# Decoder layer with routed experts: blank rows moved behind each expert's records, the last waits moved to SyncE, and low parts multiplied last

## The chip, the cores and the metric

The kernel runs on one core of one Trainium2 chip. The metric is the device time of one execution in microseconds (us), the median of three runs.

## What is computed

One pre-norm decoder layer in fp32 on x of 32 batches x 128 tokens x 128 features, with a context of 32 x 128 x 96.

```
x = x + attn(layernorm(x))
    h = x Wh + bh;  q = sigmoid(x Wq + bq);  k = sigmoid(x Wk + bk);  v = x Wv + bv     (16 heads of 8)
    num = q (k^T v);  den = q . sum(k);  out = relu((layernorm(num / den) * (h + beta)) Wo + bo)
x = x + cross(layernorm(x), ctx)          (16 heads of 64, softmax over 128 keys, q from x, k and v from ctx)
x = x + ffn(layernorm(x))
    logits = x gate_w;  expert = argmax;  score = sigmoid(max)                          (8 experts)
    ffn = swiglu(x; shared weights) + swiglu(x * score; weights of the expert)          (inner width 256)
```

## The kernel before

**Engines and order.** One block holds a hand-written program for each of five engines: PE (matmuls), DVE, ACT, POOL and SP, which issues the loads. Each loop runs over beats (n, b): n is a batch, from FIRST = -7 to 31, b one of four quarters of a batch's heads. Four batches form a group g, of eight. At each beat tables name which steps of self-attention (`s1`), of the second norm and of the FFN (`ffn`) an engine issues between the pieces of cross-attention (`make_qk`, `make_v`, `scores`, `turn_probs` at L1342, `prob_v`, `out_product`). Engines meet at semaphores alone; the 8 PSUM banks are handed on in rings: `claim(ring, name)` waits until the tenant before has been emptied, `ring.freed(name)` is the wait for that.

**Products.** A product of precision is three passes over one bank (`product3`, L1213): high weights on high data, high on low, low on high. The high part of transposed data is ACT's rounded copy out of PSUM; the low part is DVE's subtraction of that copy from the same bank: L718 for the normed x, L791 for x1 after self-attention, L786 for the context, L805 for the FFN's h. With the low part done, the bank of the transposes is free. PE waits for this (`r1.freed((g, 0))` ahead of "project first pair", `r1.freed((g, 12 or 13))` ahead of the first q or k piece, `ring.freed((g, "h"))` ahead of the logits, L1286, although these read ACT's copy alone). `scores(m, j)` (L1332) waits for q pieces 2 and 3 of its pair of batches before its first half. `stay_awake(count)` (L1400) issues warm-up passes on the identity, whose result nobody reads: 22 at the start, 7 ahead of the first projections.

**Routing.** For each group POOL scatters records to the DRAM tensor `routed` (L581): row by row, 257 fp32 words (1028 bytes) with the normed token, the shared part and the token's number. Each of 8 experts has a region of REGION = 4224 rows, a ninth area holds 128 blank rows. A blank row has zeros and a token number from 4096 on, so that its output is dropped by a bounds check. Before, the first 128 rows of each region are blank too: SP writes all nine blocks early (L478, semaphore `blank_in`), and records start at row 128 of a region. `next_row` holds, per expert, the row behind its last record.

**Tables.** DVE counts records on one partition and works out which tile of 128 rows belongs to which expert, in small entries, each followed by a wait for itself (`entry`, semaphore `table`). `first_table` and `fill_first_table` (L929 to L945) run after seven groups and give 21 full tiles (ROUND1). `second_table` runs after the eighth and gives 18 tiles (ROUND2) for the rest. Before, the second round is aligned to the end of a region: its first tile of an expert may reach back over rows that the first round has done, or over the blank rows in front; two entries of `count_tiles` (L905, L907) work out that start, `first`, and the distance between neighbours, `stride`.

**Expert tiles.** SP loads the routed weights in three DMAs that all add to `wr_in`: gate (L493), up (L494) and, once two batches ahead of the end no longer need the buffer of kT, down (L497). Then it loads tiles in order, one DMA of 128 rows each at a row read from the table (`load_tile`, L500 to L506), 15 buffers in a ring. ACT copies a tile's gate and up weights (L1177), PE turns it and multiplies (L1458, L1469, L1486), ACT and DVE do the SwiGLU and the residual (L1029), POOL writes rows to the output by token number (L659, semaphore `out_in`). ACT and PE both wait for all three weight loads ahead of tile 0:

```
act.wait_ge(wr_in, 16 * 3)          # ACT, ahead of copy_weights(0), L1177
pe.wait_ge(wr_in, 16 * 3)           # PE, ahead of the loop over tiles
```

The last batch's output product (at j = 1) and the last group's FFN steps (PE_TAIL, POOL_TAIL) are issued from inside the loop over tiles. Before, POOL's writes 4 to 21 each wait for an earlier write (`written`), and write 21 for all of the first round; at the end POOL waits for the last 15 writes.

Of the kernel before, what the change touches and what calls it, by code (L numbers as in the profile page):

```python
# [14 lines left out]
P = 128  # L15
# [40 lines left out]
def decoder_layer(nc, x, ctx_in, Wh, bh, Wq, bq, Wk, bk, Wv, bv, beta, ln_w, ln_b, Wo, bo,  # L56
# [9 lines left out]
    GB = 4  # L66
# [13 lines left out]

    TILES = ROUND1 + ROUND2
# [4 lines left out]
    with ctx:  # L86
# [91 lines left out]
        blank = sb("blank", [P, ROW])  # L178
        region = sb("region", [1, E])
# [102 lines left out]
        blank_in = sem("blank_rows_written")  # L282
        rec_in = [sem(f"tile_landed_{i}") for i in range(RING)]
# [145 lines left out]
        TABLE_1, TABLE_2 = 14, 27  # L429
# [14 lines left out]
        def _(sp):  # L444
# [32 lines left out]
            for e in range(E + 1):  # L477
                sp.dma_start(routed[e * REGION:e * REGION + P, :], blank[:]).then_inc(blank_in, 16)  # L478
# [16 lines left out]

            sp.wait_ge(s_ready, 4 * (B - 2))
# [14 lines left out]
            sp.wait_ge(blank_in, 16 * (E + 1))  # L511
# [8 lines left out]
            for j in range(ROUND1, TILES):  # L520
                load_tile(j)


        @block.gpsimd
        def _(pool):
# [36 lines left out]
            def ffn(g, step):  # L562
# [12 lines left out]
                if step.startswith("scatter"):  # L575
                    pool.wait_ge(rows_in, g + 1)
# [40 lines left out]
            nc.gpsimd.iota(next_row[:], [[REGION, E]], base=P, **ramp).then_inc(consts, 1)  # L617
# [4 lines left out]
            nc.gpsimd.iota(region[:], [[REGION, E]], base=P, **ramp).then_inc(consts, 1)  # L622
# [25 lines left out]
            def written(j):  # L648
# [21 lines left out]
            for j in range(TILES - RING, TILES):  # L670
                pool.wait_ge(out_in[j % RING], 16 * (j // RING + 1))
# [3 lines left out]
        def _(dve):  # L675
# [221 lines left out]
            def count_tiles(tiles, compare):  # L897
# [31 lines left out]
            def first_table():  # L929

                nc.vector.tensor_copy(first[:, 0:E], region[:])
# [6 lines left out]
            def fill_first_table():  # L938
# [5 lines left out]
                                                     op0=ALU.mult, op1=ALU.add))  # L944
                assert entries[0] == TABLE_1  # L945
# [260 lines left out]
        def _(pe):  # L1206
# [10 lines left out]

            def turned(ring, g, u, src, wide=D):
                ps = claim(ring, (g, u))
                for b in range(GB):  # L1220
                    last = pe.transpose(ps[0:wide, b * S:(b + 1) * S], src[:, b, 0:wide], ident[:])  # L1221
                last.then_inc(ring.ready, 1)

            def s1(g, step):
# [3 lines left out]
                if step in ("project first pair", "project second pair"):  # L1228
                    pe.wait_ge(*r1.freed((g, 0)))
                    for u in ((1, 2) if step == "project first pair" else (3, 4)):  # L1230
# [44 lines left out]
            def ffn(g, step):  # L1275
# [41 lines left out]
            def scores(m, j):  # L1317

                pair, cols = m // 2, slice((m % 2) * S, (m % 2) * S + S)
                if j == 0 and m % 2 == 0:  # L1320

                    pe.wait_ge(*r1.freed(("q", pair, 2)))
                    pe.wait_ge(*r1.freed(("q", pair, 3)))
                    if m == 0:
# [43 lines left out]
            def make_qk(part, pair, i):  # L1368
                ps = claim(r1, (part, pair, i))
                g = pair // 2  # L1370
                cols = slice((pair % 2) * 2 * S, (pair % 2) * 2 * S + 2 * S)
                if i == 0:
# [3 lines left out]
                for c in range(2):  # L1376
# [148 lines left out]
```

## Time and profile before

| what | value |
|---|---|
| median of three runs | 613.53 us (613.31 to 613.81) |
| the profiled execution | 613.61 us, span 611.15 us |
| mean granted clock of PE | 0.99 of full speed |
| PE busy | 575.6 us (94%) |
| PE's weight loads | 528.0 us (86%) |
| DVE busy | 430.1 us (70%) |
| ACT busy | 432.4 us (71%) |
| POOL busy | 312.7 us (51%) |

The span runs from the first to the last record of the trace; the execution's own time lies 2.5 us above it. PE is busy nearly all the time up to the last twentieth of the span, where POOL's output writes go on. Two kinds of view are used below. In the timelines a row is "start us, duration us, engine, line, operation, out<-in", with the idle time before it and what ended that in brackets. In the table by windows a row gives a stretch of time, its length, the busy time of PE, PEld, DVE, ACT and POOL in it (with the number of instructions), the granted clock, the mean busy share of the DMA engines and the GB/s they moved.

### The profile page before, as it was taken

The page shows a single profiled execution, that of the slowest core. Times are in us where ns is not written, and L with a number is a line of the kernel's source. Part 1 is how long each engine was busy: PE and PEld are TensorE (multiplying, and loading weights), DVE is VectorE, ACT ScalarE, POOL GpSimd, SP SyncE. Part 2 cuts the span into 40 slices and gives each one's busy share as a digit, 9 for nine tenths or more (in the row PEclk, how much of TensorE's full clock was granted, in tenths as well). Part 3 has the DMA queues.
Part 4 walks back from the last instruction along what each step waited for, and adds up shares of the span by engine and source line. Part 5 has one row for each costly group of instructions (what it writes and reads, how often), then busy time and mean ns, then how long its engine had stood idle before and what let it go on. Part 6 is the DMA issues. An engine that isn't in the chain of part 4 may idle for free.

```text
span 611.1 us, 15124 instructions
## 1 busy us (share of the span) xinstructions
PE 575.6 (94%) x5467; PEld 528.0 (86%) x5467; DVE 430.1 (70%) x1185; ACT 432.4 (71%) x1514; POOL 312.7 (51%) x331
## 2 busy tenths in 40 slices
PE   7887999999999999999999999999999999899991
PEld 7776998998999889989998889989898987789991
DVE  3868666878685858776876686777756568588771
ACT  2559778677877777677867686768777876666870
POOL 3635653375237643675347525754563436346673
PEclk8999999999999999999999999999999999999997
DMA  7440000000010000010000000000310201232520
GB/s 166 102 93 14 18 2 1 20 14 2 1 29 13 27 2 14 19 38 1 14 19 30 8 14 2 27 10 3 129 37 10 70 3 53 87 107 87 167 85 13
DMA packets 24953, 23.68 MB, mean 39 GB/s; under 512 B 6976, under 2 KB 22464, under 8 KB 24880
## 3 DMA queue, kind: packets, MB, share of 16 engines
q1 hardware_dynamic: 21520, 15.96, 9.9%
q0 software_dynamic: 2784, 6.50, 3.1%
q8 instruction: 44, 0.72, 0.5%
q10 hardware_dynamic: 576, 0.26, 0.4%
q14 instruction: 29, 0.24, 0.1%
HBM read 15.03 MB, written 7.95 MB: 38 GB/s over the span
## 4 chain that ended last, share of the span: by engine, by line
PE 64%; ACT 16%; DVE 11%; issue 3%; POOL 3%; DMA 1%; ACTq 0%; POOLq 0%; DVEq 0%
PE bank L1214 8%; PE bank L1332 8%; PE bank L1364 8%; PE bank L1353 7%; PE bank L1342 7%; PE bank L1216 7%; PE bank L1215 7%; ACT prob L1088 7%; PE bank L1469 3%; PE bank L1221 2%; PE bank L1486 2%; PE bank L1313 2%; ACT probT L1094 2%; POOL out_dram L659 1%; ACT L1059 1%
## 5 line engine op out<-in xcount | busy, mean ns | idle before, releaser
L1088 ACT ACTIVATE prob<-bank,mneg 128x128 f32<-128x128 f32 x512 | 183.4, 388 | 63.4 <-DVE mneg L857 63.3
L589 POOL TENSOR_TENSOR prob<-prob,rden 128x512 f32<-128x512 f32 x128 | 131.1, 1045 | 104.1 <-DVE rden L864 103.9
L1088 ACT ACTIVATION_READ_ACCUMULATOR prob<-bank,mneg 128x1 f32 x512 | 115.8, 226 | 0.0
L1094 ACT COPY probT<-bank 128x512 f32<-128x512 f32 x128 | 78.0, 609 | 19.2 <-PE bank L1342 18.5
L857 DVE TENSOR_REDUCE mneg<-bank 128x4 f32<-128x512 f32 x128 | 83.2, 671 | 2.5 <-PE bank L1332 2.5
L1342 PE MATMUL bank<-ident,prob 128*128 128x128 f32 x512 | 78.6, 276 | 3.4 <-POOL prob L589 2.0
L528 POOL TENSOR_TENSOR rstd<-var_eps,neg_half 128x4 f32<-128x4 f32 x24 | 24.7, 1030 | 98.4 <-DVE var_eps L691 98.4
L1342 PEld LDWEIGHTS bank<-ident,prob 128*128 128x128 f32 x512 | 59.6, 142 | 10.5 <-ACT probT L1094 3.1
L1332 PE MATMUL bank<-kT,qT 64*128 64x128 f32 x1024 | 66.2, 279 | 0.7 <-ACT prob L1088 0.4
L1332 PEld LDWEIGHTS bank<-kT,qT 64*128 64x128 f32 x1024 | 59.9, 187 | 6.7 <-issue 2.9
L1364 PE MATMUL bank<-xwo,oT 128*128 128x128 f32 x512 | 63.7, 277 | 0.5 <-ACT oT L1098 0.5
L874 DVE COPY V<-bank 128x512 f32<-128x512 f32 x62 | 42.8, 690 | 29.7 <-PE bank L1216 28.4
L1353 PE MATMUL bank<-probT,V 128*64 128x128 f32 x1024 | 63.0, 276 | 0.0
L1364 PEld LDWEIGHTS bank<-xwo,oT 128*128 128x128 f32 x512 | 59.8, 192 | 2.9 <-ACT qT L1108 1.2
L1353 PEld LDWEIGHTS bank<-probT,V 128*64 128x64 f32 x1024 | 55.2, 137 | 4.0 <-issue 0.3
L659 POOL DMA_INDIRECT out_dram<-probT,prob x39 | 38.4, 985 | 24.9 <-DVE probT L1029 16.9
L1214 PE MATMUL bank<-xn2T_hi,xwq_hi 128*128 128x256 f32 x128 | 39.3, 307 | 2.4 <-issue 1.5
L1469 PE MATMUL bank<-oT,qT 128*128 128x128 f32 x312 | 41.1, 275 | 0.0
L1214 PE MATMUL bank<-ctxT_hi,xwk_hi 96*128 96x256 f32 x128 | 39.2, 306 | 0.4 <-DVE ctxT_lo L786 0.4
L1469 PEld LDWEIGHTS bank<-oT,qT 128*128 128x128 f32 x312 | 38.0, 192 | 0.2
L581 POOL DMA_INDIRECT routed<-record,row_i x32 | 32.6, 1020 | 8.0 <-issue 5.4
L1098 ACT COPY oT<-bank 128x512 f32<-128x512 f32 x64 | 35.6, 601 | 1.2 <-PE bank L1353 0.3
(196 smaller groups left out, 1359.7 us busy)
## 6 DMA issues: line engine op xcount, KB each, us to landing
prob<-routed SPq DMA_DIRECT2D x39, 128.5 KB, 2.2
s_work<-in_x_dram SPq DMA_DIRECT2D x8, 256.0 KB, 2.8
ctx_nat<-in_ctx_dram SPq DMA_DIRECT2D x8, 192.0 KB, 2.6
routed<-blank SPq DMA_DIRECT2D x9, 128.5 KB, 3.5
s_work<-in_L_ffn_rt_gate_dram SPq DMA_DIRECT2D x1, 1024.0 KB, 5.5
s_work<-in_L_ffn_rt_up_dram SPq DMA_DIRECT2D x1, 1024.0 KB, 9.5
out_dram<-probT,prob POOLq DMA_INDIRECT x39, 2.5
prob<-in_L_xattn_Wq_dram SPq DMA_DIRECT2D x1, 512.0 KB, 7.8
```

The lines of the kernel that those rows point to most:

```text
L589: nc.gpsimd.tensor_tensor(view, view, spread(rden[:, m % 2, c * NC:(c + 1) * NC], 2, S), ALU.mult)\
L659: pool.indirect_dma_start(out.rearrange("b s d -> (b s) d"), bass.IndirectOffsetOnAxis(ap=rec[:, j % RING, 2 * D:].bitcast(I32), axis=0), ...
L857: nc.vector.tensor_reduce(mneg[:, m % 2, c * NC:(c + 1) * NC], score_bank[c][:].rearrange("p (h k) -> p h k", k=S), AX.X, ALU.max, negate= ...
L874: nc.vector.tensor_copy(V[:, m % 2, half * 512:(half + 1) * 512], ps[:])\
L1088: last = nc.scalar.activation(prob[:, m % 2, p * S:(p + 1) * S], score_bank[c][:, i * S:(i + 1) * S], ACT.Exp, bias=mneg[:, m % 2, p:p + 1 ...
L1094: nc.scalar.copy(probT[:, m % 2, c * 512:(c + 1) * 512], made(r1, ("T", m, c))[:])\
L1214: pe.matmul(ps, w_hi_, t_hi, start=True, stop=False)
L1332: last = pe.matmul(score_bank[2 * j + half][:, i * S:(i + 1) * S], qT[rows, pair % 2, 4 * j + i, cols], kT[rows, pair % 2, 4 * j + i, cols ...
L1342: last = pe.transpose(ps[:, i * S:(i + 1) * S], prob[:, m % 2, p * S:(p + 1) * S], ident[:])
L1353: last = pe.matmul(ps[DH * half:DH * half + DH, i * S:(i + 1) * S], V[:, m % 2, h * DH:(h + 1) * DH], probT[:, m % 2, p * S:(p + 1) * S], ...
L1364: last = pe.matmul(ps[:, 0:D], oT[:, m % 2, k * S:(k + 1) * S], xwo[:, k, :], start=(k == 0), stop=(k == NK - 1))
L1469: last = pe.matmul(gu_bank[(j - 1) % 3][:, c * P:(c + 1) * P], w4[(j - 1) % 3][:, c * P:(c + 1) * P], recT[:, (j - 1) % 2], start=True, st ...
```

## The change

It has two parts.

*Blank rows, the second round and the last waits.* SP writes only the ninth block of blank rows early. Regions start at row 0. DVE's first table begins with a copy of `next_row` to integers, `tail_i`; when that is there (TAILS = 1), SP reads it expert by expert and writes 640 blank rows (AFTER) behind the expert's last record of the first seven groups: eight DMAs on SP's queue, ahead of the down weights. POOL's first scatter of the last group waits for them (`tails_in`). The second round goes forward from where the first ended, so its last tile of an expert runs into blank rows; the entry for `first` goes and the one for `stride` moves to the first table. No row is read by two tiles any more; POOL's waits for earlier writes go, and its last 15 waits move to the end of SP's program.

*Passes and waits of PE.* In "project first pair", and in the first of four q or k pieces of a pair of batches, PE waits for the high part alone, issues the two passes that need it for both halves, then waits for the freed bank and issues the low part's passes. The logits wait for the high part; the wait for the freed bank moves to "gate and up". The scores of half j wait for q pieces 2j and 2j + 1. Seven warm-up passes ahead of the first projections become three.

```diff
+    AFTER = GB * S + P
+        tail_i = sb("tail_i", [1, E], I32)
+        tails_in = sem("blank_rows_behind_written")
-        TABLE_1, TABLE_2 = 14, 27
+        TAILS, TABLE_1, TABLE_2 = 1, 16, 27
...
-            for e in range(E + 1):
-                sp.dma_start(routed[e * REGION:e * REGION + P, :], blank[:]).then_inc(blank_in, 16)
+            sp.dma_start(routed[E * REGION:E * REGION + P, :], blank[:]).then_inc(blank_in, 16)
...
             sp.dma_start(gu_v[:, :, I:], rt_up.rearrange("e h i -> h e i")).then_inc(wr_in, 16)
 
+            sp.wait_ge(table, TAILS)
+            for e in range(E):
+                tail = sp.value_load(tail_i[0:1, e:e + 1], min_val=e * REGION, max_val=e * REGION + TOKENS - GB * S)
+                sp.dma_start(routed[bass.ds(tail, AFTER), :].rearrange("(c p) n -> p c n", p=P),
+                             spread(blank[:], 1, AFTER // P)).then_inc(tails_in, 16)
+
             sp.wait_ge(s_ready, 4 * (B - 2))
             sp.dma_start(rt_dn.rearrange("p (k n) -> p k n", n=D),
...
             for j in range(ROUND1, TILES):
                 load_tile(j)
+
+            for j in range(TILES - RING, TILES):
+                sp.wait_ge(out_in[j % RING], 16 * (j // RING + 1))
...
                 if step.startswith("scatter"):
+                    if g == NG - 1 and step == "scatter 0":
+
+                        pool.wait_ge(tails_in, 16 * E)
...
-            nc.gpsimd.iota(region[:], [[REGION, E]], base=P, **ramp).then_inc(consts, 1)
+            nc.gpsimd.iota(region[:], [[REGION, E]], base=0, **ramp).then_inc(consts, 1)
...
             def write_out(j):
-
-                if 4 <= j <= ROUND1:
-                    written(j - 4)
-                if j == ROUND1:
-                    for i in range(1, 4):
-                        written(j - 4 + i)
                 pool.wait_ge(y_done, j + 1)
...
-            for j in range(TILES - RING, TILES):
-                pool.wait_ge(out_in[j % RING], 16 * (j // RING + 1))
...
-                if tiles == ROUND2:
-
-                    entry(nc.vector.scalar_tensor_tensor(out=first[:, 0:E], in0=ntiles[:], scalar=-float(P),
-                                                         in1=next_row[0:1, :], op0=ALU.mult, op1=ALU.add))
-                    entry(nc.vector.tensor_tensor(stride[:], first[:, 1:], first[:, 0:E], ALU.subtract))
...
             def first_table():
 
+                entry(nc.vector.tensor_copy(tail_i[:], next_row[0:1, :]))
...
+                entry(nc.vector.tensor_tensor(stride[:], first[:, 1:], first[:, 0:E], ALU.subtract))
                 assert entries[0] == TABLE_1
...
+                if step == "project first pair":
+                    pe.wait_ge(xT_hi, g + 1)
+                    held = [(u, claim(r1, (g, u))[:, 0:3 * D], slice((u - 1) * S, u * S)) for u in (1, 2)]
+                    for u, ps, cols in held:
+                        two_of_three(ps, xnT_hi[:, cols], wkvh_hi[:], low_t=wkvh_lo[:])
+
                     pe.wait_ge(*r1.freed((g, 0)))
-                    for u in ((1, 2) if step == "project first pair" else (3, 4)):
+                    for u, ps, cols in held:
+                        third(ps, xnT_lo[:, cols], wkvh_hi[:]).then_inc(r1.ready, 1)
...
                 if step == "logits":
                     ps = claim(ring, (g, "l"))
-                    pe.wait_ge(*ring.freed((g, "h")))
+                    pe.wait_ge(h3_hi, g + 1)
...
                 if step in ("gate and up 0", "gate and up 1"):
                     k = int(step[-1])
+
+                    pe.wait_ge(*ring.freed((g, "h")))
...
-                if j == 0 and m % 2 == 0:
-
-                    pe.wait_ge(*r1.freed(("q", pair, 2)))
-                    pe.wait_ge(*r1.freed(("q", pair, 3)))
+                if m % 2 == 0:
+
+                    pe.wait_ge(*r1.freed(("q", pair, 2 * j)))
+                    pe.wait_ge(*r1.freed(("q", pair, 2 * j + 1)))
...
                 if i == 0:
-                    pe.wait_ge(*r1.freed((g, 12 if part == "q" else 13)))
+                    pe.wait_ge(hi_in[1 if part == "q" else 0], g + 1)
...
+                    for c, (w, dst) in enumerate(halves):
+                        two_of_three(dst, w_hi_[:, w], t_hi, low_w=w_lo_[:, w], start=(c == 0))
+
+                    pe.wait_ge(*r1.freed((g, 12 if part == "q" else 13)))
+                    for c, (w, dst) in enumerate(halves):
+                        last = third(dst, w_hi_[:, w], t_lo, stop=(c == 1))
+                else:
+                    for w, dst in halves:
+                        last = product3(dst, w_hi_[:, w], w_lo_[:, w], t_hi, t_lo)
...
                     if (n, b) == (-7, 3):
-                        stay_awake(7)
+                        stay_awake(3)
```

SP's queue before, from the load of routed up weights on (s_work and kT are the buffers that these weights reuse, prob that of the tiles):

```order
L494 DMA s_work<-in_L_ffn_rt_up_dram 128x8x256
L497 DMA kT<-in_L_ffn_rt_down_dram 128x16x128 [waits scores_ready]
L440 TENSOR_LOAD row_tab [waits records_written_even,blank_rows_written,records_written_odd,tile_table_chain,r1_made]
L506 ISA
L506 DMA prob<-routed 128x257
```

SP's queue now, from the same load on, with the first and the last of the eight blocks of blank rows (the six between read as the last):

```order
L496 DMA s_work<-in_L_ffn_rt_up_dram 128x8x256
L500 TENSOR_LOAD tail_i [waits tile_table_chain]
L500 ISA x2
L501 ISA
L501 DMA routed<-blank 128x5x257
...
L500 TENSOR_LOAD tail_i
L500 ISA x2
L501 ISA
L501 DMA routed<-blank 128x5x257
L505 DMA kT<-in_L_ffn_rt_down_dram 128x16x128 [waits scores_ready]
L443 TENSOR_LOAD row_tab [waits records_written_even,blank_rows_written,records_written_odd,tile_table_chain,r1_made]
```

The load of the down weights, which stood straight behind the up weights, now stands behind a wait for DVE's table and eight DMAs of 640 rows, and so does every tile.

PE's queue before, from the seven warm-up passes to the first two projections of group 0 (in a row the passes of one product: L1214, L1215, L1216):

```order
L1400 MATMUL bank<-ident 128x128 x7
L1214 MATMUL bank<-wkvh_hi,xnT_hi 128x384 [waits s1_emptied_dve,s1_weights_low_part]
L1215 MATMUL bank<-wkvh_lo,xnT_hi 128x384
L1216 MATMUL bank<-wkvh_hi,xnT_lo 128x384
...
L1216 MATMUL bank<-wkvh_hi,xnT_lo 128x384
```

The same stretch of PE's queue now (L1221 and L1225 are the two passes of `two_of_three`, L1228 is `third`):

```order
L1429 MATMUL bank<-ident 128x128 x3
L1221 MATMUL bank<-wkvh_hi,xnT_hi 128x384 [waits xT_high_part,s1_weights_low_part]
L1225 MATMUL bank<-wkvh_lo,xnT_hi 128x384
L1221 MATMUL bank<-wkvh_hi,xnT_hi 128x384
L1225 MATMUL bank<-wkvh_lo,xnT_hi 128x384
L1228 MATMUL bank<-wkvh_hi,xnT_lo 128x384 [waits s1_emptied_dve]
L1228 MATMUL bank<-wkvh_hi,xnT_lo 128x384
```

The wait for DVE (`s1_emptied_dve`, the low part) moved from the first of six passes to the fifth, and the two passes with the low part stand last.

## Rows read from the trace of the kernel before

**Rows 1.** The page's chain that ended last: shares of the span by engine.
```profile
PE 64%; ACT 16%; DVE 11%; issue 3%; POOL 3%; DMA 1%; ACTq 0%; POOLq 0%; DVEq 0%
```
**Rows 2.** The same chain in order of time: start us, us, what.
```profile
586.87 0.30 DVE probT L1029
...
602.66 0.98 POOL out_dram L659
```
**Rows 3.** Timeline of ACT, from 527 us on.
```profile
527.07 0.58 ACT L1094 COPY probT<-bank 128x512 f32<-128x512 f32 x1 [1.64 <-PE bank L1342]
527.74 0.62 ACT L1177 COPY qT<-s_work 128x512 f32 x1
```
**Rows 4.** Timeline of SP's queue: DMA issues.
```profile
28.78 4.28 SPq L478 DMA_DIRECT2D routed<-blank  x9
...
481.35 0.86 SPq L497 DMA_DIRECT2D kT<-in_L_ffn_rt_down_dram  x1
...
526.39 3.62 SPq L506 DMA_DIRECT2D prob<-routed  x5
```
**Rows 5.** Timeline of DVE: the first table's begin and last entry.
```profile
511.17 0.15 DVE L931 COPY first<-region 1x8 f32<-1x8 f32 x1
...
525.50 0.15 DVE L943 SCALAR_TENSOR_TENSOR first<-cnt,region 1x8 f32<-1x8 f32 x1
```
**Rows 6.** The page's DMA issues: KB each, us from issue to landing.
```profile
gate<-in_L_ffn_gate_w_dram SPq DMA_DIRECT2D x1, 4.0 KB, 7.1
...
kT<-in_L_ffn_rt_down_dram SPq DMA_DIRECT2D x1, 0.5 KB, 6.5
```
**Rows 7.** Windows: stretch, length, PE, PEld, DVE, ACT, POOL, clock, DMA share, GB/s.
```profile
483.60:487.10 3.50, 3.50 (x30) 3.37 (x29) 2.57 (x5) 3.50 (x15) 0.99 (x1) 1.00 0.96 287
...
29.60:34.20 4.60, 4.21 (x34) 3.89 (x32) 4.39 (x24) 2.34 (x4) 1.86 (x2) 1.00 0.93 239
...
30.00:31.00 1.00, 1.00 (x9) 0.96 (x8) 0.97 (x5) 0.89 (x2) 0.00 (x0) 1.00 0.81 269
...
33.00:34.00 1.00, 0.81 (x8) 0.62 (x6) 0.96 (x6) 0.00 (x0) 0.66 (x1) 1.00 1.09 200
...
439.00:440.00 1.00, 1.00 (x24) 1.00 (x22) 1.00 (x3) 0.09 (x1) 1.00 (x2) 1.00 1.08 383
...
12.00:13.00 1.00, 1.00 (x7) 1.00 (x6) 0.49 (x1) 0.00 (x0) 0.71 (x3) 0.50 1.05 284
```
**Rows 8.** Timeline of PE and DVE at the first projections.
```profile
10.91 2.34 PE L1400 MATMUL bank<-ident 128*128 128x128 f32 x14
...
11.80 0.69 DVE L718 TENSOR_TENSOR xnT_lo<-bank,xnT_hi 128x512 fp32r<-128x512 f32 x1 [0.40 <-ACT xnT_hi L1055]
...
12.90 0.67 PE L1214 MATMUL bank<-wkvh_hi,xnT_hi 128*128 128x384 f32 x1
```
**Rows 9.** Timeline of DVE and ACT at the first q pieces and scores.
```profile
35.72 0.69 DVE L791 TENSOR_TENSOR xn2T_lo<-bank,xn2T_hi 128x512 fp32r<-128x512 f32 x1 [1.43 <-ACT xn2T_hi L1069]
...
40.74 1.28 ACT L1088 ACT_TABLE_LOAD   x1
```
**Rows 10.** Waits of PE's weight load: sum us, count, mean us.
```profile
PEld bank L1214 <- DVE xnT_lo L718: 2.4, 5, 0.5
```
**Rows 11.** Timeline of PE at the last group's logits.
```profile
538.76 1.06 PE L1286 MATMUL bank<-gate,h3T 128*128 128x8 f32 x8 [0.51 <-DVE h3T_lo L805]
```
**Rows 12.** The chain in order of time, inside the second table.
```profile
552.20 0.17 DVE first L905
```
**Rows 13.** Timeline of POOL's output writes around tile 21.
```profile
577.34 0.98 POOL L659 DMA_INDIRECT out_dram<-probT,prob  x1 [0.30 <-issue]
580.86 0.98 POOL L659 DMA_INDIRECT out_dram<-probT,prob  x1 [2.54 <-DVE probT L1029]
```
**Rows 14.** DVE's outputs of a tile from 570 us: shortest/mean/longest ns, first to last start.
```profile
L1029 DVE TENSOR_TENSOR probT<-bank,prob x21: 285/292/293, 570.9 to 598.9; 128x128 f32<-128x128 f32 x21
```
**Rows 15.** Instructions of L86, the block's end, on POOL.
```profile
L86 POOLq DRAIN  x1: 5866/5866/5866, 605.1 to 605.1; - x1
```

More of the change, by code:

```diff
@@ L510, in _ @@
             sp.wait_ge(table, TABLE_1)
-            sp.wait_ge(blank_in, 16 * (E + 1))
+            sp.wait_ge(blank_in, 16)
             sp.wait_ge(routed_in[0], 16 * GB * (NG // 2))
@@ L929, in first_table @@
             def first_table():
+                entry(nc.vector.tensor_copy(tail_i[:], next_row[0:1, :]))
+                assert entries[0] == TAILS
                 nc.vector.tensor_copy(first[:, 0:E], region[:])
@@ L1216, in product3, with two_of_three, third @@
                 return pe.matmul(ps, w_lo_, t_hi, start=False, stop=True)
+            def two_of_three(ps, w_hi_, t_hi, low_w=None, low_t=None, start=True):
+                pe.matmul(ps, w_hi_, t_hi, start=start, stop=False)
+                if low_w is not None:
+                    pe.matmul(ps, low_w, t_hi, start=False, stop=False)
+                else:
+                    pe.matmul(ps, w_hi_, low_t, start=False, stop=False)
+            def third(ps, w_, t_, stop=True):
+                return pe.matmul(ps, w_, t_, start=False, stop=stop)
             def turned(ring, g, u, src, wide=D):
@@ L1227, in s1 @@
                     turned(r1, g, 0, xn)
-                if step in ("project first pair", "project second pair"):
+                if step == "project first pair":
[3 more added lines that the diff above has]
+                        two_of_three(ps, xnT_hi[:, cols], wkvh_hi[:], low_t=wkvh_lo[:])
                     pe.wait_ge(*r1.freed((g, 0)))
-                    for u in ((1, 2) if step == "project first pair" else (3, 4)):
+                    for u, ps, cols in held:
+                        third(ps, xnT_lo[:, cols], wkvh_hi[:]).then_inc(r1.ready, 1)
+                if step == "project second pair":
+                    for u in (3, 4):
                         ps = claim(r1, (g, u))
@@ L1371, in make_qk @@
                 cols = slice((pair % 2) * 2 * S, (pair % 2) * 2 * S + 2 * S)
+                if part == "q":
+                    w_hi_, w_lo_, t_hi, t_lo = xwq_hi, xwq_lo, xn2T_hi[:, g % 2, cols], xn2T_lo[:, g % 2, cols]
+                else:
+                    w_hi_, w_lo_, t_hi, t_lo = xwk_hi, xwk_lo, ctxT_hi[:, g % 2, cols], ctxT_lo[:, g % 2, cols]
+                halves = [(slice((2 * i + c) * P, (2 * i + c + 1) * P), ps[:, c * 2 * S:(c + 1) * 2 * S])
+                          for c in range(2)]
                 if i == 0:
-                    pe.wait_ge(*r1.freed((g, 12 if part == "q" else 13)))
+                    pe.wait_ge(hi_in[1 if part == "q" else 0], g + 1)
                     if pair == 0:
                         pe.wait_ge(w_lo, 1 if part == "k" else 2)
-                for c in range(2):
-                    w = slice((2 * i + c) * P, (2 * i + c + 1) * P)
-                    dst = ps[:, c * 2 * S:(c + 1) * 2 * S]
-                    if part == "q":
-                        last = product3(dst, xwq_hi[:, w], xwq_lo[:, w], xn2T_hi[:, g % 2, cols],
-                                        xn2T_lo[:, g % 2, cols])
-                    else:
-                        last = product3(dst, xwk_hi[:, w], xwk_lo[:, w], ctxT_hi[:, g % 2, cols],
-                                        ctxT_lo[:, g % 2, cols])
+                    for c, (w, dst) in enumerate(halves):
[3 more added lines that the diff above has]
+                        last = third(dst, w_hi_[:, w], t_lo, stop=(c == 1))
+                else:
+                    for w, dst in halves:
+                        last = product3(dst, w_hi_[:, w], w_lo_[:, w], t_hi, t_lo)
                 last.then_inc(r1.ready, 1)
```

6 lines of the change are left out of this document (2 added, 4 removed).

## The prediction

> **What bounds the kernel now.** I read the chain of waits first, then the timelines around its turning points, then the DMA windows. The chain is PE's for nearly two thirds of the span [rows 1], so a wait of PE that goes is worth its length, while DVE, ACT and POOL matter only where the chain passes through them. It does so in two places that the change touches. At the end PE leaves the chain at 586.87: from there to 602.66 it runs through POOL's output writes (L659), one each 1.28 us [rows 2]. And where the expert tiles begin, PE can start only when ACT has copied tile 0's weights, which waits for the three loads of routed weights; that wait costs nothing today, since ACT's copy at 527.74 follows straight on the one at 527.07 [rows 3]. The third load, the down weights, was issued at 481.35, some 46 us ahead [rows 4]. This head start is what the change spends.
>
> The profiled execution took 613.61 us for a span of 611.15; the sum is made against 613.6. The median of the three runs is 613.53, so no correction is needed. About 0.2%, 1.2 us, is what a measurement can tell from no change.
>
> **The cost: blank rows ahead of the down weights.** Before, nine DMAs wrote 128 blank rows each from 28.78 on [rows 4]. Now one stays there, and eight of 640 rows come later: 8 x 640 = 5120 rows of 1028 bytes, 5.26 MB. They wait for the counts of the first seven groups, which DVE has at 511.17, where L931 runs; the new copy in front of it takes about as long, 0.15 us [rows 5]. On SP's queue these eight now stand ahead of the down weights, and those ahead of every tile. SP's queue is served in order as far as the trace shows it: the 4 KB of the gate weights, issued behind larger loads, took 7.1 us to land [rows 6].
>
> So when do the down weights land? SP issued a dependent DMA 0.74 us after DVE's last table entry (the entry of L943 ended at 525.65, the issue stands at 526.39 [rows 4, 5]), so the first issue is at 511.32 + 0.74 = 512.1. The first blank packets of today came about 0.8 us after their issue (28.78, and data in the window from 29.6 on [rows 4, 7]), which gives 512.9. Then 5.26 MB have to be written. The nearest row is the same packet to the same tensor on the same queue: today's blank rows. While SP fed them at 269 GB/s the engines kept up, at a DMA share of 0.81; from 33 us on the share is 1.09 and the rate 200 GB/s; over 29.6 to 34.2 the mean is 239 [rows 7]. I take 239, since it has the first burst and the sag in it: 5.26 MB / 239 GB/s = 22.0 us, to 534.9. The down weights themselves need 3.5 us (483.6 to 487.1, 287 GB/s [rows 7]) and about 0.7 us to be signalled (landing 6.5 us after 481.35 [rows 4, 6] is 487.85): 539.1. ACT now passes this wait at 527.1, so everything from ACT's weight copy on, PE's tiles included, comes **12.0 us later**. Nothing absorbs it: PE's own queue waits for the same weights before tile 0, and the last batch's output product and the last group's FFN stand behind that. Bounds: at the 383 GB/s that a load of routed gate weights reaches at 439 us [rows 7] the blank rows take 13.7 us and the delay is 3.7; at the 200 GB/s of the last full window 26.3 us and 16.3. PE would also idle for some 10 us. Early in the run, where it idles too, its granted clock stood at the lower level, 0.50 of full speed, in the window from 12 to 13 us [rows 7]; if that comes back when the tiles start, some of its time doubles there, 1 or 2 us that I leave to the range.
>
> POOL's new wait for these rows, ahead of the last group's first scatter, costs nothing: they are written by 536, and that scatter is issued after 555 and comes later still if the tiles do. The eight early DMAs that go had nobody waiting for them: nothing gained.
>
> **The gains, in the order of the program.**
> - *First projections.* Fourteen warm-up passes hold PE from 10.91, and the projection waits besides for the low part, done at 11.80 + 0.69 = 12.49 [rows 8]. Now six passes are issued and four of six products need only the high part, which is there when DVE's low part starts, at 11.8; the first ran at 12.90 [rows 8]. They run at the low clock [rows 7], so of these 1.1 us I take 0.7. Ends 0 and 1.1.
> - *First q and first scores.* The first q piece waits for DVE's low part, 35.72 to 36.41 [rows 9]; four of its six products now run in that time: 0.5 us. The scores no longer wait for the last two pieces, but ACT's table load at 40.74 stands next on that path [rows 9] and takes the rest. Ends 0 and 0.9.
> - *Steady state, 64 to 500 us.* The waits list has PE's weight load waiting five times, 2.4 us in all, for the low part of x^T [rows 10]. They lie ahead of the q piece that reuses the bank which this subtraction empties, and that claim stays. I take nothing; the other end is 2.4.
> - *Logits of the last group.* PE sat 0.51 us until DVE's low part [rows 11]; logits read ACT's plain copy alone: 0.5 us. Ends 0 and 0.5.
> - *Second table.* Two entries of about 0.2 us each leave the DVE stretch of the chain [rows 12]: 0.4 us. Their like in the first table run while the chain is on PE and POOL, covered by DVE's idle time. Ends 0 and 0.5.
> - *POOL's pause.* The write at 577.34 was followed by one at 580.86 and not at 578.62 [rows 13]: it waited for all first-round writes. That wait goes: 2.2 us. POOL's last write moves from 602.66 to 600.4, and DVE's last output, 598.9 + 0.3 [rows 14], is still earlier, so the whole gain counts. Ends 0 and 2.2.
> - *The last waits.* POOL's DRAIN starts at 605.1, 1.4 us after its last write ended (602.66 + 0.98), and takes 5.87 us, to the end [rows 15]. With the waits on SP it can start at once: 1.3 us, if its length is its own. If it lasts until the writes have landed, nothing.
>
> Gains: 0.7 + 0.5 + 0.5 + 0.4 + 2.2 + 1.3 = **5.6 us** (0 to 8.9 by the ends). The sum: 613.6 - 5.6 + 12.0 = **620.0 us**.
>
> **Rivals.**
> *B, blank rows at the pace of loads.* If the sag by 33 us came from those few rows and not from writing as such, 16 engines would move the blank rows like the 383 GB/s load: delay 3.7, time 613.6 - 5.6 + 3.7 = 611.7. For it: 269 GB/s was carried at a share of 0.81. Against it: the share went over 1 while the rate fell [rows 7]. The Trainium skill's page HBM Reference, section Specifications (TRN2), has a rule for this side: one core streaming alone reaches about 425 GB/s, limited by its 16 DMA engines. By it the rows would take an estimated 12.4 us and the sum be 610.4; the loads of this trace come near it, its blank writes do not.
> *C, faster: the weights are not held up.* If the down weights' reads pass the blank writes within the queue, ACT's wait is as free as today and only the gains remain: 608.0. It holds as long as the weights land before 527.7, which leaves the blank rows 10.6 us, a rate of 500 GB/s or a way around them. For it speaks only that reads and writes need not share a limit; the gate weights' 7.1 us [rows 6] speak against it.
> *D, the sag deepens.* The share stays over 1 and the rate falls on as more rows queue up, as it did from 269 to 200 GB/s within 3 us [rows 7]. At half of the forecast's pace, 119 GB/s, the delay is 34 us and the time 642.
>
> **Numbers.** The forecast (A), delay 10 to 17, gains 3 to 7: 0.64, with 616 to 627 as its own range, nearly all of it slower (0.62 slower, 0.02 same). B: 0.20, on the border (0.10 faster, 0.09 same, 0.01 slower). C: 0.12, faster. D: 0.04, slower. So faster 0.22, same 0.11, slower 0.67. The range 610 to 627 holds A and nearly all of B and leaves out C and D, 0.16.
>
> **What would show it.** Right: ACT's first weight copy well after the probability copy before it, ended by the DMA of the down weights; PE idle ahead of the tiles for 10 us or so; blank rows' windows with a share near 1 and 200 to 270 GB/s; POOL's writes without the pause; POOL's DRAIN straight behind its last write. Wrong: a down load that lands before ACT is free (C), or windows of blank rows at 350 GB/s and more (B). A DRAIN that grows by what the waits took would cost 1.3, and a gap of PE that shrinks at each group's projections would add up to 2.4.

## The result and the profile after

The changed kernel takes 625.53 us (median of 8 runs, 624.07 to 627.31), the kernel before 613.42 in the runs that go with it: a ratio of 1.0201 with a 95% interval of 1.0186 to 1.0217, or 12.1 us slower; the interval lies clear of 1 and reaches to both sides of 2%. The forecast was 620.0, 6.4 us slower, in a range of 610 to 627. The profiled execution took 626.54 us, 1.0 above the median, for a span of 624.81.

The page's chain that ended last has two new entries against [rows 1], DMA at 3% and SP's queue at 2%:

```profile
PE 64%; ACT 16%; DVE 10%; DMA 3%; SPq 2%; issue 2%; POOL 1%; POOLq 0%; ACTq 0%; DVEq 0%
```

The same chain in order of time shows where they stand (start us, us, what). It leaves the engines for SP's issues of the blank rows (L501), follows the load of the down weights for 16.32 us, and comes back to ACT at the first weight copy:

```profile
524.91 1.48 SPq L501
...
526.45 0.12 SPq L505
...
526.60 16.32 DMA kT<-in_L_ffn_rt_down_dram
...
543.60 0.30 ACT qT L1178
```

ACT's timeline says the same as a wait; before, the second of these copies followed straight on the first [rows 3]:

```profile
526.52 0.58 ACT L1095 COPY probT<-bank 128x512 f32<-128x512 f32 x1 [1.64 <-PE bank L1364]
543.60 0.62 ACT L1178 COPY qT<-s_work 128x512 f32 x1 [16.49 <-DMA kT<-in_L_ffn_rt_down_dram]
```

SP's timeline, against [rows 4]: the eight DMAs of 640 rows, then the weights, then the tiles.

```profile
511.75 14.64 SPq L501 DMA_DIRECT2D routed<-blank  x8
526.60 3.42 SPq L505 DMA_DIRECT2D kT<-in_L_ffn_rt_down_dram  x1
531.24 13.81 SPq L514 DMA_DIRECT2D prob<-routed  x8
```

The windows have the columns of [rows 7]. As long as the blank rows go out (the row 512.70 to 538.90) the DMA engines are full, with a share of 1 and more, and their rate falls from 331 GB/s to 155. PE, which last ran at 528.4, stands at the lower of its two clock levels (0.50) from 531 on; it is back at the upper one at 551, having worked almost without a break from 545.3.

```profile
513.00:515.00 2.00, 2.00 (x17) 1.87 (x16) 1.30 (x4) 0.45 (x1) 0.96 (x1) 1.00 1.01 331
520.00:522.00 2.00, 2.00 (x36) 1.82 (x30) 1.53 (x8) 1.67 (x5) 1.55 (x2) 1.00 1.08 270
...
534.00:536.00 2.00, 0.00 (x0) 0.00 (x0) 0.00 (x0) 0.00 (x0) 0.00 (x0) 0.50 1.26 155
...
512.70:538.90 26.20, 13.73 (x143) 12.15 (x141) 10.48 (x29) 9.17 (x34) 9.08 (x10) 0.84 1.08 247
...
548.00:550.00 2.00, 2.00 (x12) 2.00 (x11) 0.76 (x3) 0.67 (x2) 0.00 (x0) 0.50 0.46 122
551.00:553.00 2.00, 2.00 (x21) 2.00 (x20) 1.31 (x4) 1.96 (x6) 0.33 (x1) 1.00 0.44 140
```

PE stood idle for 15.04 us, where the prediction had some 10, and the wait that ended last is the one for the load of tile 0, not for the weights (first row below). Its last output product (16 passes of L1386, which is L1364 of before) ran at the lower level and took 3.75 us, where it took 2.02 before:

```profile
543.42 0.45 PE L1487 MATMUL bank<-ident,prob 128*128 128x128 f32 x1 [15.04 <-DMA prob<-routed]
...
545.33 3.75 PE L1386 MATMUL bank<-xwo,oT 128*128 128x128 f32 x16 [1.46 <-ACT oT L1099]
```

Laid side by side at the same events, the two traces account for the whole difference of the spans (lines as in the kernel before; the change moves them down by one to three):

| event | before, us | after, us | gained (-) or lost since the row above |
|---|---|---|---|
| first low part of x (DVE L718) | 11.80 | 11.43 | -0.37 |
| first projection emptied (DVE L726) | 14.32 | 13.36 | -0.59 |
| first low part of x1 (DVE L791) | 35.72 | 36.03 | +1.27 |
| first row maximum (DVE L857) | 41.50 | 41.25 | -0.56 |
| last row maximum | 517.24 | 516.69 | -0.30 |
| ACT's copy of tile 0's weights (L1177) | 527.74 | 543.60 | +16.41 |
| of tile 5's weights | 537.96 | 556.26 | +2.44 |
| of tile 12's weights | 553.76 | 571.30 | -0.76 |
| of tile 20's weights | 566.85 | 584.02 | -0.37 |
| of tile 38's weights | 592.94 | 610.11 | 0.00 |
| end of POOL's last write | 603.64 | 618.70 | -2.11 |
| end of the span | 611.15 | 624.81 | -1.40 |

The last column adds up to 13.7 us. The medians differ by 12.1; the profiled execution of the change is one of its longer ones, and the -0.37 and the +1.27 belong to that run. The first entry is when x landed in that run. The +1.27 is a stretch at the lower clock that the kernel before does not show at that place; it comes and goes from run to run (last section; the window has the columns of [rows 7]):

```profile
26.00:28.00 2.00, 2.00 (x11) 2.00 (x10) 1.64 (x2) 0.73 (x2) 1.80 (x1) 0.50 0.01 4
```

The rest are the change's own terms. At the logits PE no longer stands still (first row below, PE's timeline; the 0.51 us of [rows 11] are gone), and POOL's writes pass tile 21 without the pause of [rows 13] (POOL's timeline):

```profile
556.40 0.96 PE L1306 MATMUL bank<-gate,h3T 128*128 128x8 f32 x8
```
```profile
594.60 0.98 POOL L664 DMA_INDIRECT out_dram<-probT,prob  x1 [0.30 <-issue]
595.88 0.98 POOL L664 DMA_INDIRECT out_dram<-probT,prob  x1 [0.31 <-DVE probT L1030]
```

### The profile page after: what moved, and what is told of

The parts are those of the page before. It is cut to its first block, busy times and chain, and to the rows that moved or that the text cites. A ratio compares the mean times of both kernels' runs of the same rounds, so it can differ in the third digit from the quotient of the medians.

```text
span 624.8 us, 15156 instructions
## 1 busy us (share of the span) xinstructions
PE 578.6 (93%) x5459; PEld 531.1 (85%) x5459; DVE 429.7 (69%) x1185; ACT 432.1 (69%) x1514; POOL 312.5 (50%) x331
## 4 chain that ended last, share of the span: by engine, by line
PE 64%; ACT 16%; DVE 10%; DMA 3%; SPq 2%; issue 2%; POOL 1%; POOLq 0%; ACTq 0%; DVEq 0%
PE bank L1386 7%; PE bank L1354 7%; PE bank L1364 7%; ACT prob L1089 7%; PE bank L1375 7%; PE bank L1215 7%; PE bank L1217 6%; PE bank L1216 6%; PE bank L1498 4%; DMA kT<-in_L_ffn_rt_down_dram 3%; PE bank L1233 2%; PE bank L1515 2%; ACT probT L1095 2%; PE bank L1221 2%; DVE mneg L860 1%
## 5 line engine op out<-in xcount | busy, mean ns | idle before, releaser
L1364 PE MATMUL bank<-ident,prob 128*128 128x128 f32 x512 | 78.6, 276 | 3.4 <-POOL prob L603 1.9
L1364 PEld LDWEIGHTS bank<-ident,prob 128*128 128x128 f32 x512 | 59.6, 142 | 10.5 <-ACT probT L1095 3.1
L1386 PE MATMUL bank<-xwo,oT 128*128 128x128 f32 x512 | 65.4, 282 | 1.5 <-ACT oT L1099 1.5
L1386 PEld LDWEIGHTS bank<-xwo,oT 128*128 128x128 f32 x512 | 61.4, 196 | 4.0 <-issue 1.7
L1178 ACT COPY qT<-s_work 128x512 f32 x39 | 24.3, 624 | 16.5 <-DMA kT<-in_L_ffn_rt_down_dram 16.5
L1215 PE MATMUL bank<-xwv_hi,ctxT_hi 96*128 96x512 f32 x64 | 30.8, 481 | 1.4 <-ACT oT L1099 1.3
## 6 DMA issues: line engine op xcount, KB each, us to landing
routed<-blank SPq DMA_DIRECT2D x8, 642.5 KB, 11.1
```

The costliest lines, as they stand in the source:

```text
L1215: pe.matmul(ps, w_hi_, t_hi, start=True, stop=False)
L1364: last = pe.transpose(ps[:, i * S:(i + 1) * S], prob[:, m % 2, p * S:(p + 1) * S], ident[:])
L1386: last = pe.matmul(ps[:, 0:D], oT[:, m % 2, k * S:(k + 1) * S], xwo[:, k, :], start=(k == 0), stop=(k == NK - 1))
```

## The experiments

**Is it the weights, or all that stands behind the blank rows?** One run puts the down weights ahead of the blocks.

```diff
+            sp.wait_ge(s_ready, 4 * (B - 2))
+            sp.dma_start(rt_dn.rearrange("p (k n) -> p k n", n=D),
+                         rt_down.rearrange("e (k p) n -> p (e k) n", p=P)).then_inc(wr_in, 16)
+
             sp.wait_ge(table, TAILS)
             for e in range(E):
...
-            sp.wait_ge(s_ready, 4 * (B - 2))
-            sp.dma_start(rt_dn.rearrange("p (k n) -> p k n", n=D),
-                         rt_down.rearrange("e (k p) n -> p (e k) n", p=P)).then_inc(wr_in, 16)
```

> The changed kernel with the down weights issued ahead of the eight blocks of blank rows on SP's queue. Theory A (SP's queue is served in order, and whatever stands behind the 5.26 MB of blank rows lands after them): the weights land near 488 as in the kernel before and ACT copies tile 0's weights near 527, but tile 0 itself still stands behind the blank rows, which ended near 538.8, so PE turns tile 0 near 540 and not at 543.4: 620 to 623 us. Rival R1 (only the weights are held up, tiles of 128 rows get through): PE starts near 528 and the time is about 609.

Measured: 625.18 us, ratio 1.0193 (1.0162 to 1.0223), no better than the change. ACT's copy is back in its place, PE's gap is not closed; the tile's own load ends it now (timelines of ACT and of PE in this run):

```profile
529.02 0.62 ACT L1178 COPY qT<-s_work 128x512 f32 x1
```
```profile
544.36 0.45 PE L1487 MATMUL bank<-ident,prob 128*128 128x128 f32 x1 [14.14 <-DMA prob<-routed]
```

R1 falls: tiles of 128 rows do not get through either. The number expected, 620 to 623, was too low. In this run's profile everything up to ACT's copy lay 1.8 us later than in that of the change (a later x and the lower clock early), so the blocks also started later (513.60). Counted from there, PE turned tile 0 after 30.8 us, against 31.7 in the change: 0.9 us sooner and not the 3.4 expected, as the blocks took longer to land (13.9 us in the middle against 11.1). ACT's copy of tile 5's weights came after 41.7 us against 44.5. By the traces the early weights are thus worth some 2.8 us to the tiles, which the median of this run does not show.

**Bytes, or the number of issues?** 384 rows in place of 640.

```diff
-    AFTER = GB * S + P
+    AFTER = 3 * P
```

> The changed kernel with 384 blank rows behind each expert in place of 640 (enough for this data, not for any). Theory A (bytes at some 204 GB/s): 3.16 MB take 15.5 us, to 528.2; the down weights land some 4.1 us later and ACT copies near 533 and not at 543.6: 613 to 615 us. Rival R2 (the price is that of eight waits, table reads and issues on SP, the same for any size): over 620 us.

Measured: 618.9 us, ratio 1.0098 (1.0083 to 1.0113). The wait of ACT shrank from 16.49 to 10.86 us, so the price goes with the size and R2 falls, but by less than in proportion: the last of these rows went out 20.5 us after the first, 3.16 MB at 154 GB/s, against 5.26 MB in 26.2 us, 201 GB/s, in the change. The expectation of 613 to 615 used 204. In both stretches 1.2 to 1.3 MB of other traffic moved as well, which weighs more beside the smaller blocks; but the rate of all traffic was lower too, 219 GB/s against 247, and why is open.

**Packets, or bytes?** The same 384 rows, but a partition's three rows lie side by side in DRAM and go out as one run of 3084 bytes.

```diff
-        blank = sb("blank", [P, ROW])
+        blank = sb("blank", [P, AFTER // P, ROW])
...
-                sp.dma_start(routed[bass.ds(tail, AFTER), :].rearrange("(c p) n -> p c n", p=P),
-                             spread(blank[:], 1, AFTER // P)).then_inc(tails_in, 16)
+                sp.dma_start(routed[bass.ds(tail, AFTER), :].rearrange("(p c) n -> p (c n)", p=P),
+                             blank[:].rearrange("p c n -> p (c n)")).then_inc(tails_in, 16)
```

> The run with 384 blank rows, but each partition writes three neighbouring rows as one run of 3084 bytes. If the price goes by packets (1028 bytes each took 45 ns or more, and the engines were full): a third of the packets, the blank rows done in under 12 us, ACT's first weight copy within 2 us of its copy before, 609 to 612 us. If it goes by bytes written: as with 384 single rows, 618 to 619 us.

Measured: 614.39 us, ratio 1.0003 (0.9983 to 1.0023): 4.5 us better than with single rows by the medians, and 5.5 by ACT's wait (10.86 to 5.38 us), though neither expectation was met. The rows took 14.9 us in place of 20.5, and all traffic together ran faster, 303 GB/s against 219 (windows of this run and of the one before, over the rows' time):

```profile
512.00:526.90 14.90, 12.94 (x131) 11.60 (x132) 10.56 (x29) 9.25 (x34) 9.15 (x10) 1.00 0.99 303
```
```profile
510.30:530.80 20.50, 13.69 (x142) 12.10 (x141) 10.47 (x28) 9.15 (x33) 9.05 (x10) 0.95 1.08 219
```

So part of the price is the shape of the rows: full engines move single rows of 1028 bytes slower. The Trainium skill's page DMA: Bandwidth & Descriptors, section How a descriptor splits into AXI transactions, has a descriptor (one contiguous run of bytes) that starts on a 256-byte boundary go out in pieces of 256 bytes plus one for what is left over, and one that starts elsewhere begin with a piece cut at the boundary below. By that, three rows in one run have fewer such odd pieces than three single rows. The run agrees with the direction; no run here shows the pieces.

**What the lower clock costs.** Warm-up passes fill PE's gap ahead of its wait for the weights, 60 and then 85.

```diff
             pe.wait_ge(table, TABLE_1)
+            stay_awake(60)
             pe.wait_ge(wr_in, 16 * 3)
```

> The changed kernel with 60 warm-up passes of PE ahead of its wait for the weights. Theory A with the clock (after some 15 idle us PE runs its first 7 us of tiles at the lower level): with PE busy in the gap the granted clock stays at the upper level, the last output product takes 1.9 us and not 3.75, and the time falls by 1.5 to 2.4, to 623.1 to 624.0. If the lower clock there is hidden behind ACT's and SP's work: no change, 625.5.

With 60 passes the gap was still open for 3.75 us, the clock fell right behind it, at 546.0, and the output product took 3.75 us as in the change. This run decides nothing.

> The changed kernel with 85 warm-up passes ahead of PE's wait for the weights, so that the gap before tile 0 is nearly full (60 left 3.75 us open, and the clock fell in them). Theory A with the clock: the last output product takes 1.9 us and not 3.75, and from ACT's first weight copy to its sixth 11.0 us pass and not 12.7. If the tiles' first steps are bound by ACT and SP: the same 12.7 us. The time itself depends on when the weights land, 623 to 630 us.

With 85 the product took 1.95 us, and from ACT's first weight copy to its sixth 10.0 us passed (544.61 to 554.62), against 12.66 in the change and 10.22 in the kernel before. The lower clock behind the gap is worth 2.4 to 2.7 us. PE's timeline with 85 passes (a pass is two instructions here):

```profile
527.25 19.25 PE L1429 MATMUL bank<-ident 128*128 128x128 f32 x170
...
546.45 1.95 PE L1386 MATMUL bank<-xwo,oT 128*128 128x128 f32 x16
```

The medians did not fall, however: 629.51 us with 60 passes (ratio 1.0272, 1.0247 to 1.0296), 628.29 with 85 (1.0265, 1.0225 to 1.0306; the runs spread from 625.0 to 632.1). In both profiles the blocks of blank rows took longer to land, 14.0 and 13.7 us in the middle against 11.1 in the change, as in the first run of this section (13.9), which has no such passes. ACT's first weight copy came 34.1 and 33.9 us after the first issue of the blocks, against 31.9, and that uses up most of what the clock gave back with 85 passes. Why the rows took longer in these runs stays open, and so do the other, longer executions with 85 passes, of which there is no trace.

**The second part alone.** The kernel before with the new order of passes, the finer waits and three warm-up passes.

> The kernel before with the second part of the change alone (passes with the low part last, finer waits, three warm-up passes). By the prediction's sum 0.7 + 0.5 + 0.5 = 1.7 us come off: 611.8. By the two traces, where DVE's first row maximum is 0.25 us earlier and its last one 0.55, 0.5 to 1.1 come off: 612.4 to 612.9. If the second part gains nothing by the end: 613.4.

Measured: 611.25 us, ratio 0.9974 (0.9958 to 0.9989). The gain is 1.6 us, and the sum of the prediction, 1.7, is inside the interval of 0.7 to 2.6; so is most of the second expectation, 0.5 to 1.1, and this run does not separate the two.

**Is the first part any good without its cost?** Behind the final counts 128 blank rows per expert are enough, 1.05 MB, and only the second round needs them. The next run issues them after the first round's last load.

```diff
-        TAILS, TABLE_1, TABLE_2 = 1, 16, 27
+        TABLE_1, TAILS, TABLE_2 = 15, 16, 27
...
                 load_tile(j)
+            sp.wait_ge(table, TAILS)
+            for e in range(E):
+                tail = sp.value_load(tail_i[0:1, e:e + 1], min_val=e * REGION, max_val=e * REGION + TOKENS)
+                sp.dma_start(routed[bass.ds(tail, P), :], blank[:]).then_inc(tails_in, 16)
             sp.wait_ge(routed_in[1], 16 * GB * (NG // 2))
+            sp.wait_ge(tails_in, 16 * E)
...
                 if third == 0:
+                    entry(nc.vector.tensor_copy(tail_i[:], next_row[0:1, :]))
```

> The changed kernel with the blank rows cut and put off: 128 rows behind each expert's final record, issued by SP after the last first-round tile load, once DVE has the final counts; the down weights and the first round are ahead of them again, POOL's scatter no longer waits, the second round's loads do. Theory A: the delay of the weights (16.4 us) and the low clock behind it go, the gains stay: the kernel before less 1.7 for the passes, 2.1 for POOL's pause and 1.5 for the end, plus some 0.3 for a table entry: 607 to 609 us. Rival R3 (the 1 MB of blank rows now holds the second round's loads, whose first tile PE turns 2.9 us after its issue in the kernel before): a gap of PE at tile 21 and 611 us or more.

Measured: 609.74 us, ratio 0.9938 (0.9918 to 0.9958), between the two expectations. The large cost is gone, and R3's gap is there, 1.31 us at the second round's first tile (PE's timeline):

```profile
570.33 0.33 PE L1483 MATMUL bank<-ident,prob 128*128 128x128 f32 x1 [1.31 <-DMA prob<-routed]
```

The same with the eight DMAs ahead of the load of tile 18, which is in no hurry:

```diff
+                if j == 18:
+                    sp.wait_ge(table, TAILS)
+                    for e in range(E):
+                        tail = sp.value_load(tail_i[0:1, e:e + 1], min_val=e * REGION, max_val=e * REGION + TOKENS)
+                        sp.dma_start(routed[bass.ds(tail, P), :], blank[:]).then_inc(tails_in, 16)
                 load_tile(j)
```

> late_128 with its eight DMAs of 128 blank rows issued ahead of the load of tile 18 and not behind that of tile 20 (DVE's final counts are there at 549.4 in late_128, SP issued the first block at 555.55). Theory: the second round's first load then waits for POOL's scatter alone, PE's gap of 1.31 us at tile 21 goes, and nothing else moves: about 608.4 us. Rival: loads 18 to 20 are now behind the blocks and PE waits there: 609.7 or more.

Measured: 607.62 us, ratio 0.9900 (0.9882 to 0.9918), 5.7 us below the kernel before and the fastest of all; the rival falls. PE goes from the first round into the second without a gap; SP issues the first block at 547.88 and not at 555.55 (2.4 us of that are because all up to ACT's first weight copy came earlier in this profile). From tile 20's weight copy to tile 38's 26.09 us pass, as in the kernel before, against 27.62 in the version before this one. That is 1.5 us of the 2.1 between the two medians; the rest is not traced to a cause.

**Would the place in the queue have been enough?** Blocks of 640 rows as in the change, but behind the loads of tiles 0 to 14.

```diff
             for j in range(ROUND1):
...
+                if j == RING:
+                    sp.wait_ge(table, TAILS)
+                    for e in range(E):
...
+                        sp.dma_start(routed[bass.ds(tail, AFTER), :].rearrange("(c p) n -> p c n", p=P),
+                                     spread(blank[:], 1, AFTER // P)).then_inc(tails_in, 16)
                 load_tile(j)
```

> The changed kernel with its eight DMAs of 640 rows moved behind the loads of tiles 0 to 14, so that the weights and the first 15 tiles are ahead of them; sizes as in the change. Theory A: ACT's first copy is back near 527, but 26 us of blank rows from about 539 to 565 now hold POOL's first scatter of the last group (555.5 in the kernel before) and the loads from tile 15 on (turned at 560.6 before): 614 to 619 us. Rival R6 (place in the queue is all, the engines have room): under 611 us.

Measured: 621.78 us, ratio 1.0126 (1.0101 to 1.0152), more than the 614 to 619 expected. ACT's copy is back at 527.37, but the rows hold POOL's first scatter of the last group for 12.88 us, and PE waits 7.18 us for tile 15, and 2.47 more later (timelines of POOL and PE):

```profile
566.41 0.96 POOL L595 DMA_INDIRECT routed<-record,row_i  x1 [12.88 <-DMA routed<-blank]
```
```profile
566.41 0.47 PE L1487 MATMUL bank<-ident,prob 128*128 128x128 f32 x1 [7.18 <-DMA prob<-routed]
```

R6 falls: with 5.26 MB, this later place on the queue holds up other work in turn.

**The end and the pause, each put back.** On the first late version the last 15 waits return to POOL:

```diff
                 for step in POOL_TAIL.get(j, ()):
                     ffn(NG - 1, step)
+            for j in range(TILES - RING, TILES):
+                pool.wait_ge(out_in[j % RING], 16 * (j // RING + 1))
```

> late_128 with the last 15 waits back at the end of POOL's program. Theory A (POOL's DRAIN starts when POOL's program ends and takes some 6 us of its own): 1.3 to 1.5 us slower than late_128, and 7.3 us from the end of POOL's last write to the end of the span, as in the kernel before. Rival R4 (the DRAIN only lasts until the writes have landed): no difference, and the changed kernel's 5.8 us have another cause.

Measured: 611.14 us against 609.74, 1.4 us slower, though the intervals of the two overlap; the traces decide. POOL's DRAIN (in the block's end, as in [rows 15]) starts 3.8 us later and is 1.8 us shorter (first row: waits on SP; second row: waits on POOL); from the end of the last write to the end of the span it is 6.1 us in the first case and 7.5 in the second. R4 falls: some 5.8 us of the DRAIN come after POOL's last write when the waits are on SP, and waits on POOL add their own 1.4 ahead of it. The 15 writes had all landed when the second DRAIN started, and it still took 5.87.

```profile
L87 POOLq DRAIN  x1: 7687/7687/7687, 600.8 to 600.8; - x1
```
```profile
L87 POOLq DRAIN  x1: 5866/5866/5866, 604.6 to 604.6; - x1
```

On the second late version POOL waits for all first-round writes ahead of write 21:

```diff
             def write_out(j):
+                if j == ROUND1:
+                    for i in range(ROUND1 - RING, ROUND1):
+                        pool.wait_ge(out_in[i % RING], 16 * (i // RING + 1))
                 pool.wait_ge(y_done, j + 1)
```

> late_early with a wait of POOL for all first-round writes ahead of the first second-round write, as the kernel before had it. Theory (POOL writes one tile in 1.28 us, PE makes one in 1.45, so at 17 tiles from the end the pause cannot be made up in full): 1.5 to 2.2 us slower than late_early. Rival R5 (POOL catches up 0.17 us a tile, 2.9 us in all): within 0.5 us.

Measured: 610.04 us against 607.62, 2.4 slower. The pause is 3.10 us long here, and R5 falls: the writes behind it follow each other at 1.28 us to the end without catching up (POOL's timeline at write 21). From tile 38's weight copy to the start of POOL's last write 10.29 us pass, against 7.61 without the pause. Without the pause, too, POOL lags and writes at 1.28 us nearly to the end, so the 0.17 us a tile that R5 counts on is used up already.

```profile
577.26 0.98 POOL L664 DMA_INDIRECT out_dram<-probT,prob  x1 [0.32 <-DMA out_dram<-probT,prob]
581.34 0.98 POOL L664 DMA_INDIRECT out_dram<-probT,prob  x1 [3.10 <-DVE probT L1030]
```

## Why the prediction was right in sign and short in size

- **The mechanism was as forecast.** Down weights behind blank rows on SP's queue, ACT's first weight copy late by their landing, PE idle ahead of the tiles. The run with the weights first adds what the prediction only touched: the tile loads behind the rows are held just as long, so the weights alone were not the bound, and PE's idle time was 15.0 us and not 10.
- **The step that was mis-sized is the 12.0 us of delay.** It measured 16.4. Its start was right (first issue 511.75, forecast 512.1), and the rate of all traffic in the stretch, 247 GB/s, lay near the 239 taken from [rows 7]. But the forecast gave the blank rows all of it, for 22.0 us of writing; they took 26.2. In that stretch 6.47 MB moved, 5.26 of them blank rows; 0.79 MB went over POOL's queue (q0 in the view of DMA queues for 512.7 to 538.9 below: packets, MB, share of the 16 engines), and the 0.4 MB left over, by difference, are weights and the first tile, already mixed into SP's (q1). The blank rows were left with 201 GB/s, about the lower rate among the prediction's bounds, and the weights landed at 542.9, not at 539.1. Another 0.7 us passed from there to ACT's copy at 543.60, which the forecast did not have. The sharing is read from this trace; no run took the other traffic away, and with 384 rows all traffic ran at 219 GB/s, so the forecast's rate would have been too high there in any case.

```profile
q1 hardware_dynamic: 5439, 5.66, 97.1%
q0 software_dynamic: 288, 0.79, 10.5%
```

- **POOL's new wait** for the blank rows cost nothing, as forecast: the first scatter of the last group ran at 572.75, long after they were written.
- **The clock after the gap** was left to the range at 1 or 2 us. It costs 2.4 (table above, and the run with 85 passes).
- **The gains measured 6.1 us between the two profiles, forecast 5.6.** First projections 0.59 (forecast 0.7), first q 0.56 (0.5; the same 5.2 us from the low part of x1 to the first row maximum in every run with the new passes, 5.78 before), steady state 0.30 (nothing), logits and what follows 0.76 (0.5), second table 0.37 (0.4), POOL's pause 2.11 (2.2), the end 1.40 (1.3). That the five waits on the low part of x^T [rows 10] would stay was right: the list after has them again, 2.4 us. At the end the gain came as forecast, although POOL's DRAIN grew from 5.87 to 7.63 us, which the prediction had named as a sign of being 1.3 us wrong: it started at 616.9, ahead of the end of the last write at 618.70.
- **The sum** in one line: -0.37 of x's landing, -6.1 of gains, +16.4 of delay, +2.4 and +1.3 of lower clock make +13.7 for the two profiled spans.
- **The rivals.** B (blank rows at 383 GB/s) and C (weights that pass) did not come. D came in part: the rate did sag further, to 155 GB/s at 534 to 536 us, but not to 119 for the whole stretch. The Trainium skill's page HBM Reference, section Specifications (TRN2), has about 425 GB/s for one core streaming alone. These rows did not come near it: the measured 247 GB/s for all traffic and 201 for the rows, with engines that were full, decide.

## What to carry to other kernels

Work that is put on an idle-looking queue has to be weighed in bytes against what stands behind it in that queue, and the rate for it has to be shared with the other queues that move data in the same stretch. Before moving a filler, ask for its least size and its latest moment: 128 blank rows per expert, after the final counts and ahead of the load of tile 18, held up nothing that the trace shows, and the parts of the change that were worth something (the pause, the last waits, PE's passes and finer waits) then gave 5.7 us. An engine that is made to wait a long time for data may also come back at the lower clock, as PE did here, so the price of such a wait is more than its length.

## What the runs showed that was not expected

The early clock differs from run to run. The profile before shows one stretch at the lower level (11.8 to 15.2 us), the changed kernel's a second one at 25 to 29 us, and the profile of the second part alone none. Twelve profiles, of the change and of the runs above, have the same program of PE up to there: in the first 35 us three show no such stretch, five show one, between 23 and 32 us, and four show two. The twelve executions of the second part alone lie at 609.4 to 610.6 us with a mean clock of 0.990 to 0.991 and at 611.9 to 613.6 with 0.981 to 0.987. So some 2 to 3 us of a single execution go with the clock; that it is the early clock in each of them is likely but not traced, and what decides it was not tried.

SP's reads of the table slowed down once the DMA engines were full: 0.47 and 0.29 us for the first two entries, 0.87 to 0.93 for the next five, 0.71 for the last, and two of the eight issues took 1.45 and 1.48 us where others took 0.37.
